# One edge tile in 64 fetched row by row from the queues of SyncE and ScalarE

**Profiler page.** One profiled execution on the slowest core, in us unless ns is written; L12 is line 12 of the kernel. 1 busy time (PEld: TensorE's weight loads), 2 busy tenths in 40 slices (PEclk: granted clock), 3 DMA queues, 4 the chain that ended last, 5 costly groups with the idle time before them and its releaser, 6 DMA issues. The chain is left out here.

```text
span 3060.9 us, 59315 instructions
## 1 busy us (share of the span) xinstructions
PE 2188.7 (72%) x10990; PEld 1793.5 (59%) x10990; DVE 2168.1 (71%) x8175; ACT 1033.2 (34%) x2722; POOL 1874.1 (61%) x1982
## 2 busy tenths in 40 slices
PE   7999991566666666666683566666766666679999
PEld 4666661455556555556572455565665555556668
DVE  6777764677778777777764677777777777777742
ACT  3555550233333333333330233333333333344420
POOL 1222226777777777777657777777777777514433
PEclk9999995777777777777795777777777777789989
DMA  4111114444444444444325444444444444312204
GB/s 145 45 45 45 45 39 139 112 112 113 112 111 112 112 113 112 112 112 112 91 89 151 113 112 112 112 112 111 113 112 112 112 113 112 85 56 66 62 29 141
DMA packets 167522, 303.35 MB, mean 99 GB/s; under 512 B 44371, under 2 KB 110165, under 8 KB 166790
## 3 DMA queue, kind: packets, MB, share of 16 engines
q0 software_dynamic: 84864, 228.80, 28.2%
q1 hardware_dynamic: 80278, 71.66, 7.6%
q10 hardware_dynamic: 2160, 0.86, 0.1%
HBM read 268.07 MB, written 33.08 MB: 98 GB/s over the span
## 5 line engine op out<-in xcount | busy, mean ns | idle before, releaser
L858 POOL DMA_INDIRECT rows<-table,idx_now x1664 | 1580.6, 950 | 506.9 <-issue 480.7
L1297 PE MATMUL p_part<-window,scaled 128*128 128x128 f32 x6656 | 1237.6, 351 | 221.6 <-DVE scaled L1055 139.5
L1297 PEld LDWEIGHTS p_part<-window,scaled 128*128 128x128 f32 x6656 | 1109.1, 254 | 311.8 <-ACT acc L1192 161.2
L1192 ACT ACTIVATE acc<-p_part 128x254 f32 x1664 | 637.2, 383 | 1232.7 <-PE p_part L1297 1140.7
L1055 DVE TENSOR_TENSOR scaled<-rows,p_w 128x512 f32<-128x512 f32 x832 | 565.4, 680 | 58.4 <-ACT fades L1178 58.4
L1065 DVE SCALAR_TENSOR_TENSOR acc<-acc,fades,p_part 128x1 f32 x3328 | 556.0, 208 | 32.9 <-ACT acc L1192 25.1
L1051 DVE TENSOR_TENSOR window<-p_w,rel 128x256 f32<-128x256 f32 x832 | 349.1, 420 | 125.2 <-PE p_part L1297 71.5
L459 POOL DMA_INDIRECT er_start<-fe,start_i x49 | 48.9, 999 | 308.0 <-DVE fe L544 308.0
L1248 PE MATMUL p_e<-ident,el 128*128 128x128 f32 x52 | 20.5, 394 | 283.8 <-ACT el L1168 283.8
L942 DVE TENSOR_TENSOR e<-p_e,er_now 128x128 f32<-128x128 f32 x52 | 15.2, 292 | 252.5 <-PE p_e L1248 252.5
L633 PE MATMUL p_z<-w1a,xnT 128*128 128x512 f32 x392 | 186.6, 598 | 0.5 <-ACT xnT L579 0.5
(11 more groups left out here) (298 smaller groups left out, 2509.4 us busy)
## 6 DMA issues: line engine op xcount, KB each, us to landing
rows<-table,idx_now POOLq DMA_INDIRECT x1664
table<-fe SPq DMA_DIRECT2D x49, 132.0 KB, 1.8
table<-fe_next SPq DMA_DIRECT2D x49, 132.0 KB, 1.9
x_rows<-xm SPq DMA_DIRECT2D x49, 128.0 KB, 1.7
x<-x_rows SPq DMA_DIRECT2D x49, 128.0 KB, 2.2
x<-in_x SPq DMA_DIRECT2D x48, 128.0 KB, 2.1
jx<-in_x SPq DMA_DIRECT2D x48, 128.0 KB, 2.2
out<-y SPq DMA_DIRECT2D x48, 128.0 KB, 1.7
```

Source lines behind the costliest of these rows:

```text
L858: nc.gpsimd.indirect_dma_start(out=rows[q][:, s, :], out_offset=None, in_=d[f"table{layer}"], in_offset=bass.IndirectOffsetOnAxis(ap=idx_n ...
L1192: A(c.acc[:, :, bass.ds(at[s % 8] + 1, P - 1)], p_part[s % RING][:, 0:2 * P].rearrange("p (a n) -> p a n", a=2)[:, :, 1:P], ACT.Copy).then ...
L1297: m = M(p_part[s % RING][:, a * P:(a + 1) * P], scaled[:, at, s % 2, a * P:(a + 1) * P], window[:, at, s % 2, :], start=True, stop=True)
```

**Timings so far.**

| | before |
|---|---|
| median of three runs | 3064.25 us (3058.41 to 3065.03) |
| the profiled execution | 3063.06 us, its span 3060.9 us |
| busy, share of the span | TensorE 72%, VectorE 71%, ScalarE 34%, GpSimd 61% |
| the 1664 fetches (both layers) | 1580.6 us busy, 506.9 us idle before them |

**Task.**

```python
feat = (h @ W.T).reshape(-1, H, HID)                  # 6250 x 4 x 64
e = leaky_relu(el[src] + er[dst], NEG_SLOPE)          # one number per edge and head
ex = exp(e - segment_max(e, dst)[dst])
a = ex / maximum(segment_sum(ex, dst)[dst], 1e-9)
out = segment_sum(a[:, :, None] * feat[src], dst)     # 6250 x 4 x 64
```

**Change tried.** The first tile of each odd batch is no longer fetched by GpSimd. SyncE fetches 96 of its 128 rows and ScalarE 32, each row with a DMA of its own whose address comes from a register; the node numbers are loaded eight at a time into registers. The rows land in a buffer of their own, `own_rows`, and ScalarE copies it into the tile's place at tile 11 of the batch before. SyncE starts on the next pair's rows when that copy is done and the loads for the batches are issued; ScalarE issues 8 of its rows in the even batch, after tiles 13 to 27, and 24 in the odd one.

```diff
--- before.py
+++ after.py
@@ -11,6 +11,7 @@
 I32 = mybir.dt.int32
 DVE_ONLY = (mybir.EngineType.DVE,)
 ACT_ONLY = (mybir.EngineType.Activation,)
+SP_ONLY = (mybir.EngineType.SP,)
 
 P = 128
 N, E, D = 6250, 106250, 256
@@ -36,6 +37,10 @@
 RING = 4
 SH, SD, SG = 8, 64, 64
 INNER = SH * SD
+
+
+OWN_BY_SP = 96
+OWN_BY_ACT = P - OWN_BY_SP
 
 
 class Core:
@@ -740,6 +745,9 @@
         er_at = room[:, 0:EPP * HEADS].rearrange("p (a h) -> p a h", h=HEADS)
         spread = room[:, EPP * HEADS:2 * EPP * HEADS].rearrange("p (h a) -> p h a", h=HEADS)
         first_row = sb("first_row", [P, ROW])
+        own_rows = sb("own_rows", [P, ROW])
+        own_src = sb("own_src", [1, P], I32)
+        act_src = sb("act_src", [1, PAIRS * OWN_BY_ACT], I32)
         p_part = [ctx.enter_context(nc.psum_tensor(f"p_part{i}_{layer}", [P, 512], F32)) for i in range(RING)]
         p_e = ctx.enter_context(nc.psum_tensor(f"p_e_{layer}", [P, 512], F32))
         p_carry = ctx.enter_context(nc.psum_tensor(f"p_carry_{layer}", [P, 512], F32))
@@ -756,6 +764,8 @@
                                                 "mm_done", "copied", "fixed", "cleared")))
         moved, row_in, scanned = sems(nc, ctx, *(f"{n}_{layer}" for n in ("er_moved", "row_in", "scanned")))
         gathered = sems(nc, ctx, *(f"gathered{i}_{layer}" for i in range(2)))
+        own_named, act_named, own_in, own_placed = sems(
+            nc, ctx, *(f"{n}_{layer}" for n in ("own_named", "act_named", "own_in", "own_placed")))
         loaded = sems(nc, ctx, *(f"batch_in{i}_{layer}" for i in range(2)))
 
         HELD_FE = 6
@@ -800,6 +810,7 @@
             return (q * DUOS + p) % DUOS_HELD
 
         HELD = 2 * DUOS_HELD
+        BY_POOL = (TPB, TPB - 1)
 
         with nc.Block(no_gpsimd_drain=True) as block:
             @block.sync
@@ -830,11 +841,40 @@
                     sp.wait_ge(scanned, h + 1)
                     sp.dma_start(d[f"er_edge{layer}"][h].rearrange("(p a) -> p a", p=P), spread[:, h, :]).then_inc(moved, 16)
                 sp.wait_ge(moved, 16 * (1 + HEADS))
+                def name_own(k):
+                    sp.dma_start(own_src[:], d["src"][bass.ds(2 * TPB * k + TPB, 1), :]).then_inc(own_named, 16)
+
+                def load_own(k, last=False):
+
+                    sp.wait_ge(own_named, 16 * k + 16)
+                    if not known_below(k, 1):
+                        sp.wait_ge(own_placed, k)
+                    sp.nop(nofuse=True)
+                    for o in range(0, OWN_BY_SP, 8):
+                        at = nc.values_load_multi_w_load_instructions(
+                            own_src[0:1, o:o + 8], engines=SP_ONLY, min_val=0, max_val=N - 1,
+                            skip_runtime_bounds_check_because="a node's number")[1]
+                        for r in range(8):
+                            sp.dma_start(own_rows[o + r:o + r + 1, :],
+                                         d[f"table{layer}"][bass.ds(at[r], 1), :]).then_inc(own_in, 16)
+                    if not last:
+                        name_own(k + 1)
+
+                name_own(0)
+                named = d["src"]
+                sp.dma_start(act_src[:].rearrange("o (k r) -> o k r", r=OWN_BY_ACT),
+                             bass.AP(named.tensor, named.offset + TPB * P + OWN_BY_SP,
+                                     [[0, 1], [2 * TPB * P, PAIRS], [1, OWN_BY_ACT]])).then_inc(act_named, 16)
                 load(0, 0)
                 load(1, 1)
-                with sp.Fori(1, PAIRS) as k:
+                load_own(0)
+                with sp.Fori(1, PAIRS - 1) as k:
                     load(2 * k, 0)
                     load(2 * k + 1, 1)
+                    load_own(k)
+                load(NB - 2, 0)
+                load(NB - 1, 1)
+                load_own(PAIRS - 1, last=True)
                 if layer == 1:
                     for j in range(NT):
                         sp.wait_ge(fe_ready, j + 1)
@@ -854,6 +894,8 @@
                         for s in range(TPB):
                             if s % 4 == 0:
                                 pool.wait_ge(scaled_ready, b * DUOS + s // 2 + 2)
+                            if s < TPB - BY_POOL[q]:
+                                continue
                             pool.nop(nofuse=True)
                             nc.gpsimd.indirect_dma_start(
                                 out=rows[q][:, s, :], out_offset=None, in_=d[f"table{layer}"],
@@ -1074,7 +1116,7 @@
                 def batch(b, q, ahead, more=False):
                     steps = prep(b + 1, 1 - q) if ahead else {}
                     if more:
-                        dve.wait_ge(gathered[q], (b + 2 - q) * 8 * TPB)
+                        dve.wait_ge(gathered[q], (b + 2 - q) * 8 * BY_POOL[q])
                         index(b + 2, q)
                     for p in range(DUOS):
                         k = b * DUOS + p
@@ -1162,9 +1204,16 @@
                         i = A(c.acc[:, a, o:o + w], c.acc[:, a, o:o + w], ACT.Relu, bias=c.gat_b[:, 0, a:a + 1])
                     i.then_inc(h_ready, 1)
 
-                def prep(b, q):
+                def prep(b, q, k):
+                    def place():
+                        act.wait_ge(own_in, 16 * P * k + 16 * P)
+                        act.wait_ge(scaled_ready, b * DUOS + 1)
+                        A(rows[1][:, 0, :], own_rows[:], ACT.Copy).then_inc(own_placed, 1)
+
                     def pick():
-                        act.wait_ge(gathered[q], (b + 2 - q) * 8 * TPB)
+                        act.wait_ge(gathered[q], (b + 2 - q) * 8 * BY_POOL[q])
+                        if q == 1:
+                            act.wait_ge(own_placed, k + 1)
                         A(el[:].rearrange("p (t h) -> p t h", h=HEADS), rows[q][:, :, D:D + HEADS],
                           ACT.Copy).then_inc(prep_by_act, 1)
 
@@ -1177,10 +1226,27 @@
                         act.wait_ge(prep_by_pe, by_pe(b, "fades"))
                         A(fades[q][:].rearrange("p a t -> p (a t)"), p_fade,
                           ACT.Copy).then_inc(prep_by_act, 1)
-                    return {12: pick, 19: probs, 29: copy_fades}
-
-                def batch(b, q, ahead):
-                    steps = prep(b + 1, 1 - q) if ahead else {}
+                    steps = {12: pick, 19: probs, 29: copy_fades}
+                    if q == 1:
+                        steps[11] = place
+                    return steps
+
+                def own_numbers(k, o):
+                    return nc.values_load_multi_w_load_instructions(
+                        act_src[0:1, bass.ds(OWN_BY_ACT * k + o, 8)], engines=ACT_ONLY, min_val=0, max_val=N - 1,
+                        skip_runtime_bounds_check_because="a node's number")[1]
+
+                def load_own(r, node):
+
+                    act.dma_start(own_rows[OWN_BY_SP + r:OWN_BY_SP + r + 1, :],
+                                  d[f"table{layer}"][bass.ds(node, 1), :]).then_inc(own_in, 16)
+
+                OWN_AT = ([s for s in range(13, 29, 2)], [s for s in range(TPB) if s % 4 != 3])
+
+                def batch(k, q, ahead):
+                    b = 2 * k + q
+                    steps = prep(b + 1, 1 - q, k + q) if ahead else {}
+                    own = {} if known_below(k, PAIRS) else {s: i + 8 * q for i, s in enumerate(OWN_AT[q])}
                     for s in range(TPB):
                         i = b * TPB + s
                         if s % 8 == 0:
@@ -1194,19 +1260,32 @@
                           ACT.Copy).then_inc(copied, 1)
                         if s in steps:
                             steps[s]()
+                        if s in own:
+                            r = own[s]
+                            if r == 0:
+                                act.wait_ge(own_placed, k + 1)
+                            if r % 8 == 0:
+                                nodes = own_numbers(k + 1, r)
+                            load_own(r, nodes[r % 8])
                         if layer == 1 and not ahead:
                             for m in RECTIFIED_AT.get(s, ()):
                                 rectify(m)
 
                 act.sem_inc(copied, RING)
+                act.wait_ge(act_named, 16)
+                act.nop(nofuse=True)
+                for r in range(OWN_BY_ACT):
+                    if r % 8 == 0:
+                        nodes = own_numbers(0, r)
+                    load_own(r, nodes[r % 8])
                 act.wait_ge(cleared, 5 if layer == 1 else 4)
-                for _, step in sorted(prep(0, 0).items()):
+                for _, step in sorted(prep(0, 0, 0).items()):
                     step()
                 with act.Fori(0, PAIRS - 1) as k:
-                    batch(2 * k, 0, True)
-                    batch(2 * k + 1, 1, True)
-                batch(NB - 2, 0, True)
-                batch(NB - 1, 1, False)
+                    batch(k, 0, True)
+                    batch(k, 1, True)
+                batch(PAIRS - 1, 0, True)
+                batch(PAIRS - 1, 1, False)
```

**Predicted.** The prediction took GpSimd's fetches to bound both attention layers: 3064 us, less 32 for 26 fetches removed, plus 4 for late copies and layer starts, gives 3036 us, range 3029 to 3090.

**Outcome.** Run time went down by 1.0%.

The changed kernel takes 3031.93 us (median of 4 runs, 3025.2 to 3033.05); the kernel before, run on the same chip, 3063.24 us (4 runs). The ratio is 0.9898, 95% interval 0.9886 to 0.991: 31.3 us or 1.0% faster. The profiled execution of the changed kernel took 3030.83 us, its span 3029.0 us.

A forecast was written before the change was run, and what follows sets the result against it.

The forecast's parts named there:

- GpSimd sets the pace: In both attention layers GpSimd's fetches, one every 1.25 us, set the time; 26 fewer save 32.5 us on the path.
- SyncE stays off the path: SyncE's 96 row issues per pair, with number and batch loads, take 55 to 70 us of a 78.8 us pair.
- The rival in which SyncE becomes the pacemaker: Each row costs SyncE 0.74 us, 84 us per pair, about 3168 us total; chance of slower by over 0.2%: 0.24.
- ScalarE's delays: ScalarE's 24 row issues in the odd batch, 11 to 14 us, delay some copies; 6.3 us room should absorb it.
- The room of the consumers: ScalarE waits 301.7 us for fetched rows at 48 picks of the terms, 6.3 us in each batch of 40 us.
- The 4 us taken off the gain for late copies and the start of each layer: Allowance in the attention layers for late copies and each layer's start: 4 us added back to the forecast time.

**Why the prediction was right, and which of its terms were off.**

**GpSimd sets the pace: right, and the main cause.** The prediction said that GpSimd's fetches, one every 1.25 us, set the pace of the two attention layers, so that 26 fetches fewer are worth 32.5 us on the path. Measured were 31.3 us (3063.24 to 3031.93 us), and in the trace the two fetch stages (in each attention layer, from its first fetch to its last) became 31.8 us shorter while everything outside them kept its 976 us. The kernel before with just those fetches left out, and their rows fetched by nobody, took 3030.0 us; the changed kernel with the fetches put back, into a buffer that nobody reads, took 3062.87 us against the 3063.3 us of the kernel before. So the number of GpSimd's fetches makes the gain, both ways; how the rows came instead did not matter. With a second fetch in each pair of batches left out, and its rows fetched by nobody, the time fell to 2996.74 us, so the pace is still GpSimd's.

In the Trainium skill, the page "DMA: Bandwidth & Descriptors", section "SWDGE vs HWDGE vs iDMA", says that a program on a GpSimd core computes the descriptors of GpSimd's DMAs, while those of SyncE and ScalarE come from hardware with a faster setup. The trace agrees in the order of the recorded durations: 946 ns is the median of a fetch of 128 rows on GpSimd, while a load of 128 rows on SyncE has 0.54 us. For a tile fetched row by row it is the other way round: GpSimd's one fetch is 1.25 us, and 96 rows on SyncE are 48.5 us. The change is therefore no cheaper way to fetch; it uses a queue that had little to do.

**SyncE stays off the path: right, but its price was set too high.** The prediction put a row at 0.45 to 0.6 us, 96 rows at 43 to 58 us, and all of a pair's work on SyncE at 55 to 70 us. The measured 48.5 us run from the first row to the last, and eleven of the twelve number loads (0.784 us each in the median) lie between them, so a row itself came to (48.5 - 11 x 0.784)/96 = 0.42 us. In a pair of 78.9 us that leaves 30 us for the other loads. The rival in which SyncE becomes the pacemaker, because a row costs the 0.74 us that two loads of 128 rows were apart, did not come: that distance was no price for a row of one partition. (By its own terms, 96 x 0.74 us and sixteen loads of 0.75 us, its sum is 83 us and not 84; and its 3168 us lay outside the stated range, which ended at 3090.) Even with all 128 rows on SyncE, 66 us of a pair, the kernel took 3028.48 us.

**ScalarE's delays: mis-sized.** The prediction counted 11 to 14 us of ScalarE's row issues in the odd batch of a pair and let part of them delay its copies into the accumulator. In the trace the issues mostly start while a copy or another activation runs. These rows are ScalarE's and its queue's (ACTq) in the changed kernel; the bracket has the idle time before an instruction and what ended it:

```profile
1060.24 0.38 ACT L1258 ACTIVATE acc<-p_part 128x254 f32 x1 [0.74 <-PE p_part L1376]
1060.38 0.22 ACTq L1241 DMA_DIRECT2D own_rows<-table  x1
1060.86 0.38 ACT L1258 ACTIVATE acc<-p_part 128x254 f32 x1 [0.24 <-ACT acc L1258]
...
1107.05 0.39 ACT L1258 ACTIVATE acc<-p_part 128x254 f32 x1 [0.18 <-ACT acc L1258]
1107.62 0.39 ACT L1258 ACTIVATE acc<-p_part 128x254 f32 x1 [0.18 <-ACT acc L1258]
```

The issue at 1060.38 begins 0.14 us into a copy of 0.38 us, and the next copy starts 0.24 us after the first ended; where no issue stands between, it starts 0.18 us after. These are the copies between 600 and 1400 us, kernel before first (busy us, mean ns, idle us before them and its releasers):

```profile
L1192 ACT ACTIVATE acc<-p_part 128x254 f32 x640 | 245.1, 383 | 483.3 <-PE p_part L1297 446.3 <-ACT acc L1192 32.3
L1258 ACT ACTIVATE acc<-p_part 128x254 f32 x649 | 249.0, 384 | 501.4 <-PE p_part L1376 400.6 <-issue 63.6 <-ACT acc L1258 33.9
```

The idle before a copy went from 483.3/640 = 0.755 us to 501.4/649 = 0.773 us, 0.6 us for a batch of 32 copies. In 44 waits, 63.6 us together, the profile now shows nothing that the copy waited for ("issue"), where the kernel before has no such wait; but the waits for TensorE fell by 45.7 us at the same time, so that most of this is no extra idle.

**The room of the consumers: the figure was wrong, the conclusion held.** By room the prediction meant the time for which ScalarE, when it picks the attention terms out of a batch's rows, stands waiting for their fetches. It read 301.7 us of such waits over the whole run as 6.3 us in each batch. That sum holds the start of each layer: in the first 130 us of layer 1 three such waits make 77.4 us, the longest 55.7 us. In the same stretch of 600 to 1400 us, which holds 20 of these picks, the kernel before has

```profile
L1168 ACT ACTIVATE el<-rows 128x128 f32<-128x128 f32 x20 | 6.2, 309 | 57.0 <-DMA rows<-table,idx_now 56.9
```

and the changed kernel

```profile
L1217 ACT ACTIVATE el<-rows 128x128 f32<-128x128 f32 x20 | 6.1, 305 | 31.3 <-DMA rows<-table,idx_now 31.3
```

that is 2.8 us a batch before and 1.6 us after. With all rows issued by SyncE and none by ScalarE the same wait is 44.0 us, 2.2 us a batch, so ScalarE's issues use up 0.6 us of the room, as much as its copies lost. The room was under half of what the prediction counted, and it was enough, because the delays were small as well: two errors that offset each other, which is luck and no merit of the sum. With two fetches fewer in a pair the wait is 14.8 us in 20 batches, 0.7 us each, and the gain still came in full.

**The 4 us taken off the gain for late copies and the start of each layer: too much.** This term is the reason why the forecast of 3036 us lies 4 us above the measured time, which is only 3 us above the lower end of the stated range (3029 to 3090 us). With the fetches left out and no work added, the kernel took 3030.0 us, 1.9 us less than the changed one, and the interval of its ratio (0.9874 to 0.9907) holds the changed kernel's 0.9898; in one trace of each, the two fetch stages differ by 1.1 us (2052.2 against 2053.3). The copies of the separately fetched rows into the first tile's place do come late at the start of each layer, 9.8 us in two waits, but they fall where the fetches of the second batch are still running.

**What to carry to other kernels.**

Where one engine issues DMAs back to back, with an even gap and hardly a wait, and the engines that use the data still wait for it, the time follows the number of its issues: in this kernel each one moved to a queue with little to do was worth its full period, even when it cost the other queue some forty times as long (48.5 us for 96 rows against 1.25 us for all 128). Before such a move, ask whether the other queue is done inside its turn of the loop and whether the consumers can follow the faster pace, and price an issue from issues of the same shape. Read the room of the consumers in a steady stretch; a sum over the whole run holds the waits at the start, which the change of pace here left nearly as they were (77.4 us before and 72.0 after in the first 130 us of layer 1).

**What the runs showed of the hardware.**

- A DMA of one row of 1 KB with its address in a register took SyncE 0.225 us in the record and 0.42 us from one to the next, when 0.54 us and 0.73 us stood for loads of 128 rows on the same queue.
- One load of eight node numbers into SyncE's registers took 0.784 us in the median (312 of them), about as much as two rows.
- On ScalarE a DMA issue could run while an earlier activation was still busy: 0.224 us of issue added 0.06 us (0.24 against 0.18 us) between two copies.
- GpSimd's fetch kept its 946 ns beside 128 more DMAs in each pair: the medians are 946 ns before, 946 after, and 947 with the fetches put back beside those DMAs.
